# Four fp32 chunks ahead of the split weights, a second load queue, and roots by a GpSimd power

## The chip, the cores and the metric

The kernel runs on all 8 cores of one Trainium2 chip. Each pair of cores has one of four sequences of 256 tokens; both compute the first three layers for the whole sequence, and each then computes one half of the last stages. The metric is device time in microseconds (us) of the slowest core. TensorE is the matmul engine, VectorE, ScalarE and GpSimd are the other compute engines, SyncE issues DMAs.

## The reference, cut to what matters

```python
x = L0_attn_x                                     # 4 x 256 x 256
x = x + 0.5 * moe(layernorm(x))                   # first MoE
x = x + rope_attention(layernorm(x))
x = x + 0.5 * moe(layernorm(x))                   # second MoE, same weights
x = x + 0.5 * lora_moe(layernorm(x))
x = x + landmark_attention(layernorm(x))          # "mark"
x = x + 0.5 * lora_moe(layernorm(x))

def layernorm(x): return (x - mean(x)) / sqrt(var(x) + 1e-5)
def moe(x):
    scores = sigmoid(x @ gate_w.T)                # 16 experts, top 2 of 4 groups, top 4
    g = silu(x @ W1.T) * (x @ W3.T) * combine     # 16 experts of 176 hidden units, all computed
    return g @ W2.T + (silu(x @ Ws1.T) * (x @ Ws3.T)) @ Ws2.T   # and a shared one of 352
# landmarks: norm = |x|, mean vector over the sequence, its norm, and
# score = 0.7 * norm - 0.3 * dot(x, mean) / (norm * |mean| + 1e-6)
```

## The kernel before, in words

Hidden units are laid out in CH = 25 chunks of 128: three (SC) for the shared expert, 22 for the routed ones. A chunk's weights are 128 x 768 fp32 (two up matrices and one down matrix, 384 KB). Products that need accuracy are made from bf16 halves: a value is rounded to bf16 (its high half, `w_hi`, `xT_hi`) and the rest is its low half (`w_lo`, `xT_lo`). A product is then three bf16 products: high by high, high by low, low by high. So an up (two matrices, two halves of the contraction) is 12 matmul rows of 256 columns, and a down is 6.

SyncE loads x, the first constants with the identity (`cf[:, 0:FIRST]`), chunk 0, the gate's weights and the rest of the chunks into STAGES = 10 staging places; a load into a used place waits until the chunk there is split. In the first MoE the high half is made by ScalarE (L1267) and the low half by GpSimd in three parts a chunk (L1256, the order of `range(CH)`), except chunk 1, which VectorE splits. Semaphores `w_hi_done` and `w_lo_done` count them, and `is_split` waits for them. The halves stay in SBUF, and the second MoE uses them again.

TensorE runs `first_up` (chunk 0 by parts, with the gate's logits amid them), then for each chunk c `up(c)` and, from c = LAG = 6, `down(c - 6)`; after up(8) it transposes the routing weights (`comb`), and at the end it makes the six downs that are left. up(c) needs two of three low parts of chunk c, and the PSUM place of chunk c - 4 (`h_free`). ScalarE, in the order of its program, computes silu of chunk n + 4, rounds g of chunk n and splits a later chunk; VectorE computes the routing with the first `gated` products in between, then `combined`, `gated_low` and `gated`. Every engine works strictly in the order in which the program issues.

LayerNorm (`ln_vector`): VectorE takes mean and variance (`ln_var`), ScalarE the square root (`ln_scalar`, L260; its table of functions is loaded ahead of it), and VectorE takes the reciprocal, makes a Newton step (L242 to L249) and normalizes (L251). Meanwhile TensorE runs WARM_LN = 15 products that nobody reads (L267, `keep_warm`) ahead of the transposes of the normalized x (L276). In mark ScalarE takes the roots of the squared norms and of the mean's, and `landmarks` makes a Newton step on each (L989 to L1004) before it builds the score at L1005.

## Time and profile before

| | us |
|---|---|
| median of 3 runs | 211.12 (210.8 to 212.19) |
| the profiled execution, its own time | 211.04 |
| its span on the slowest core (core 3) | 209.2 |
| spans of the other cores | 207.6 to 208.9 |

| engine | busy us | share of the span |
|---|---|---|
| TensorE, matmuls | 189.5 | 91% |
| VectorE | 143.5 | 69% |
| ScalarE | 114.9 | 55% |
| GpSimd | 58.6 | 28% |

The span runs from the first to the last instruction; some 1.8 us of the execution's own time lie outside it. Matmul rows overlap, so a busy TensorE isn't one at its peak. The shares are means over stages; GpSimd's busy time lies nearly all in the first 60 us.

### The profile page before, as it was taken

The numbers are of one execution on the slowest core, as the hardware profiler recorded it, in microseconds if no ns is written. First come the engines' busy times: TensorE is split into PE (matmuls) and PEld (weight loads), VectorE is DVE, ScalarE is ACT, GpSimd is POOL, SyncE is SP. The second block draws the span as 40 slices with busy tenths as digits, with TensorE's granted clock in tenths as the row PEclk, the third lists the DMA queues.
The fourth block names the chain that finished last, engine by engine and source line by source line (L and its number), as shares of the span: only waits on it lengthen the run. The fifth ranks groups of instructions, "written<-read, shape, count | busy, mean of one in ns | idle before, by whom it ended". The sixth has DMA issues, their size and how long they took to land.

```text
span 209.2 us, 4306 instructions; the slowest of 8 cores (207.6 to 209.2 us)
## 1 busy us (share of the span) xinstructions
PE 189.5 (91%) x1612; PEld 143.3 (68%) x1612; DVE 143.5 (69%) x403; ACT 114.9 (55%) x254; POOL 58.6 (28%) x87
## 2 busy tenths in 40 slices
PE   7399799999999999897999999999999999797864
PEld 2178688888876454576559888888876747356542
DVE  3479969576677497998277755545567569888552
ACT  2576939667435258898346342332346235779540
POOL 0479999999950005000000000000000001610000
PEclk9758999999999999999699999999999999999988
DMA  4999986699000000000000000000000000000000
GB/s 91 287 295 338 334 216 177 181 291 297 21 0 3 0 2 0 3 0 3 0 2 3 0 3 0 3 2 3 0 0 0 3 0 0 2 3 0 5 0 25
DMA packets 4773, 13.55 MB, mean 65 GB/s; under 512 B 656, under 2 KB 1296, under 8 KB 4624
## 3 DMA queue, kind: packets, MB, share of 16 engines
q1 hardware_dynamic: 4752, 13.27, 21.6%
q8 instruction: 13, 0.21, 0.4%
q14 instruction: 8, 0.07, 0.1%
HBM read 13.14 MB, written 0.13 MB: 63 GB/s over the span
## 4 chain that ended last, share of the span: by engine, by line
PE 65%; DVE 16%; ACT 8%; POOL 3%; issue 3%; DMA 3%; SPq 1%; DVEq 0%; ACTq 0%
PE pp L473 30%; PE pp L508 14%; PE pp L267 6%; POOL w_lo L1256 3%; DVE scratch L632 3%; DVE nmax L626 3%; DMA scratch<-in_wall 3%; PE pp L1208 2%; ACT scratch L675 2%; PE pp L787 2%; ACT scratch L666 2%; PE pp L905 2%; PE pp L276 1%; PE pp L732 1%; PE pp L468 1%
## 5 line engine op out<-in xcount | busy, mean ns | idle before, releaser
L473 PE MATMUL pp<-xT_hi,w_hi 128*128 128x256 bf16 x200 | 55.2, 280 | 3.1 <-ACT xT_hi L422 1.7
L473 PE MATMUL pp<-xT_hi,w_lo 128*128 128x256 bf16 x200 | 55.1, 279 | 0.0
L473 PE MATMUL pp<-xT_lo,w_hi 128*128 128x256 bf16 x200 | 54.7, 279 | 0.0
L1256 POOL TENSOR_TENSOR w_lo<-scratch,w_hi 128x256 bf16<-128x256 f32 x72 | 50.1, 733 | 9.5 <-ACT w_hi L1267 9.5
L431 ACT ACTIVATE silu<-pp 128x256 f32<-128x256 f32 x50 | 19.0, 381 | 35.9 <-PE pp L473 35.9
L322 DVE TENSOR_TENSOR QKT<-silu,pp 128x256 f32<-128x256 f32 x44 | 18.4, 419 | 22.2 <-ACT silu L431 22.0
L508 PE MATMUL pp<-w_hi,ghi 128*128 128x256 bf16 x100 | 27.2, 272 | 0.8 <-DVE glo L334 0.8
L508 PE MATMUL pp<-w_hi,glo 128*128 128x256 bf16 x100 | 27.2, 272 | 0.0
L508 PE MATMUL pp<-w_lo,ghi 128*128 128x256 bf16 x100 | 27.2, 272 | 0.0
L334 DVE TENSOR_TENSOR glo<-g,ghi 128x256 bf16<-128x256 f32 x50 | 26.4, 528 | 0.4
L1131 POOL MEMSET V<- 128x16 bf16 x1 | 0.2, 168 | 92.1 <-DVE xTf L284 92.1
L440 ACT ACTIVATE ghi<-g 128x256 bf16<-128x256 f32 x50 | 20.5, 411 | 9.3 <-DVE g L327 7.0
L473 PEld LDWEIGHTS pp<-xT_hi,w_hi 128*128 128x128 bf16 x200 | 19.6, 100 | 7.5 <-ACT xT_hi L422 3.2
L267 PE MATMUL pp<-w_hi 128*128 128x512 bf16 x96 | 23.5, 379 | 0.0
L473 PEld LDWEIGHTS pp<-xT_hi,w_lo 128*128 128x128 bf16 x200 | 20.1, 100 | 2.8
L473 PEld LDWEIGHTS pp<-xT_lo,w_hi 128*128 128x128 bf16 x200 | 20.1, 101 | 2.6
L327 DVE TENSOR_TENSOR g<-QKT,pp 128x256 f32<-128x256 f32 x44 | 18.2, 413 | 4.6 <-PE pp L522 4.6
L1267 ACT ACTIVATE w_hi<-scratch 128x768 bf16<-128x768 f32 x24 | 20.0, 836 | 1.7 <-DMA scratch<-in_wall 1.7
L666 ACT ACTIVATE scratch<-pp,nmax 128x256 f32<-128x256 f32 (+1 forms) x48 | 17.5, 493 | 2.9 <-DVE nmax L626 2.9
L267 PEld LDWEIGHTS pp<-w_hi 128*128 128x128 bf16 x96 | 9.2, 98 | 8.8
L626 DVE TENSOR_REDUCE nmax<-pp 128x4 f32<-128x1024 f32 (+1 forms) x12 | 12.4, 1039 | 2.9 <-PE pp L732 2.9
L745 PE MATMUL pp<-cf,scratch 128*128 128x128 f32 x80 | 12.0, 278 | 1.6 <-DVE scratch L632 1.5
(182 smaller groups left out, 306.6 us busy)
## 6 DMA issues: line engine op xcount, KB each, us to landing
scratch<-in_wall SPq DMA_DIRECT2D x25, 384.0 KB, 7.2
wm<-in_wmisc SPq DMA_DIRECT2D x1, 2312.0 KB, 14.8
cf<-in_const_f SPq DMA_DIRECT2D x1, 353.0 KB, 6.4
x<-in_x SPq DMA_DIRECT2D x2, 128.0 KB, 2.2
cb<-in_const_bf SPq DMA_DIRECT2D x1, 224.0 KB, 6.5
out<-x_own SPq DMA_DIRECT2D x1, 128.0 KB, 1.7
cf<-in_const_f SPq DMA_DIRECT2D x1, 72.5 KB, 3.8
gate<-in_gate SPq DMA_DIRECT2D x1, 16.0 KB, 5.3
```

What stands on the lines that cost most here:

```text
L267: nc.tensor.matmul(ps, src[:, 0:P], src[:, P:P + 512], start=True, stop=True)
L322: nc.vector.tensor_tensor(u_s[n % (2 * SLOTS)], silu_s[n % SLOTS], h3(n), ALU.mult).then_inc(S["h_free"], 1)
L327: nc.vector.tensor_tensor(g_s[n % SLOTS], u_s[n % (2 * SLOTS)], psC, ALU.mult).then_inc(S["g"], 1)
L334: nc.vector.tensor_tensor(glo_s[s], g_s[n % SLOTS], ghi_s[s], ALU.subtract).then_inc(S["glo"], 1)
L431: nc.scalar.activation(silu_s[n % SLOTS], h1(n), ACT.Silu).then_inc(S["silu"], 1)
L440: nc.scalar.activation(ghi_s[n % G_SLOTS], g_s[n % SLOTS], ACT.Copy).then_inc(S["ghi"], 1)
L473: return nc.tensor.matmul((h1(c), h3(c))[m], w[:, at], xs[:, k * SEQ:(k + 1) * SEQ], start=first, stop=last, skip_group_check=(c == 0))
L508: mm = nc.tensor.matmul(psY[q], tile(g[s], q, P), w[:, at], start=(c == 0 and n == 0), stop=(c == CH - 1 and n == 2))
L626: nc.vector.tensor_reduce(m, src.rearrange("p a (c k) -> p a c k", c=2), axis=AX, op=ALU.max, negate=True).then_inc(S["nmax"], 1)
L666: e = nc.scalar.activation(Pr[q][:, (2 * a + c) * nk:(2 * a + c + 1) * nk], psS[q][:, a * 512 + c * nk:a * 512 + (c + 1) * nk], ACT.Exp, b ...
L1256: nc.gpsimd.tensor_tensor(w_lo[:, at], tile(w_stage[c % STAGES], m), w_hi[:, at], ALU.subtract).then_inc(w_lo_done, 1)
L1267: nc.scalar.activation(w_hi[:, c * CW:(c + 1) * CW], w_stage[c % STAGES], ACT.Copy).then_inc(w_hi_done, 1)
```

## The change

- The first four chunks (DIRECT) are multiplied in fp32 straight from their staging places: `up_direct` with the fp32 transposed x, 4 products of 256 columns, and `down_direct` with g as it is, 2 products. They take no rounding of g and no low half of it. Their halves are needed only by the second MoE: the order of splitting becomes SPLIT = 0, 1, 4, 5, ..., 24, 2, 3. They keep their staging places, so the others share six; VectorE waits for the last split before the rope stage, which writes into the same space.
- VectorE no longer splits chunk 1. ScalarE splits one chunk before and one after it makes `xT_hi`, then one behind each silu from silu(1), by `split(n)`.
- On TensorE three warm products, the gate's logits and up(0) to up(3) take the place of `first_up` and up(1) to up(3). down(0) to down(2) come at c = 3, 4 and 5.
- The first constants, chunk 0 and the gate's weights are issued by ScalarE; SyncE issues x and chunk 1 on.
- The roots of all six LayerNorms and the two of the landmarks become a power on GpSimd (`ln_pool`, exponents -0.5 and 0.5 from new constants); the square roots of ScalarE, their table loads and the Newton steps go. Warm products are 12 before each transpose (6 before the last, as before) and 12 at the start (11 before).
- The scaling of the mark queries' weights moves from `mark_pool` into `rope_pool`, next to it in GpSimd's order.

```diff
-EARLY = 4
-BY_VECTOR = 1
-WARM_LN = 15
-WARM_START = 11
+DIRECT = 4
+SPLIT = [0, 1, *range(DIRECT, CH), 2, 3]
+WARM_LN = 12
+WARM_START = 12
+WARM_WEIGHTS = 3
...
+        def stage(c):
+
+            return c if c < DIRECT else DIRECT + (c - DIRECT) % (STAGES - DIRECT)
+
+        def landed(eng, c):
+            eng.wait_ge(ld_w[stage(c)], 16 * (1 if c < DIRECT else (c - DIRECT) // (STAGES - DIRECT) + 1))
+
         def is_split(eng, c, part=3):
 
-            if c == BY_VECTOR:
-                eng.wait_ge(vector_split, 1)
-            else:
-                eng.wait_ge(w_lo_done, 3 * (c - (c > BY_VECTOR)) + part)
+            eng.wait_ge(w_lo_done, 3 * SPLIT.index(c) + part)
...
-            dve.wait_ge(ln_var, S.place + 1)
-
-            at = slice(0, n)
-            link(nc.vector.tensor_scalar(half_ve[:, at], variances(n), EPS, -0.5, ALU.add, ALU.mult))
+            nc.vector.tensor_scalar(var_eps[:, 0:n], variances(n), EPS, None, ALU.add).then_inc(ln_var, 1)
             dve.wait_ge(ln_root, S.place + 1)
-            link(nc.vector.reciprocal(ry[:, at], root[:, at]))
-            for q in range(n):
-                c = slice(q, q + 1)
-                link.free(nc.vector.scalar_tensor_tensor(rt[:, c], ry[:, c], ry[:, c], half_ve[:, c], ALU.mult, ALU.mult))
-            link.wait()
-            link(nc.vector.scalar_tensor_tensor(rstd[:, at], rt[:, at], 1.5, ry[:, at], ALU.add, ALU.mult))
...
+        def ln_pool(pool, S, n=NT):
+
+            pool.wait_ge(ln_var, S.place + 1)
+            nc.gpsimd.tensor_tensor(rstd[:, 0:n], var_eps[:, 0:n], c_("minus_half")[:, 0:n], ALU.pow).then_inc(ln_root, 1)
...
+            if direct:
+                take_xT(nc.vector.tensor_copy, dve, S, moe_psT, 0)
...
+                if SLOTS <= n < SLOTS + direct:
+                    dve.wait_ge(S["down"], n - SLOTS + 1)
...
-        def moe_scalar(act, S, split):
-
-            ln_scalar(act, S)
-            split(range(0, 1))
+        def moe_scalar(act, S, split=lambda n: None, direct=0):
             nc.scalar.preload_act_table(ACT.Sigmoid)
+            split(1)
...
+                take_xT(act_copy, act, S, moe_psT, 1)
             for k in range(KT):
+                if direct:
+                    act.wait_ge(S["xtf"], KT)
+                    nc.scalar.activation(tile(xT_hi, k, SEQ), tile(xTf, k, SEQ), ACT.Copy).then_inc(S["xhi"], 1)
+                    continue
...
             for n in range(SC):
                 silu(n + 1)
                 high(n)
-                split_for(n)
+                split(1)
             for n in range(SC + 1, SC + AHEAD):
                 silu(n)
-                split_for(n - 1)
+                split(1 + (n % 2))
             for n in range(SC, CH):
                 if n + AHEAD < CH:
                     silu(n + AHEAD)
                 high(n)
-                split_for(n + AHEAD - 1)
-
-        def moe_tensor(pe, S):
...
+            def up_direct(c):
+                landed(pe, c)
+                for k in range(KT):
+                    for m in range(2):
+                        at = slice(m * D + k * P, m * D + (k + 1) * P)
+                        mm = nc.tensor.matmul((h1(c), h3(c))[m], w_stage[stage(c)][:, at], tile(xTf, k, SEQ), start=(k == m == 0),
+                                              stop=(k == KT - 1), skip_group_check=True)
+                mm.then_inc(S["up"], 1)
+
+            def down_direct(c):
+                if c < SC:
+                    pe.wait_ge(S["h_free"], c + 1)
+                else:
+                    pe.wait_ge(S["g"], c - SC + 1)
+                for q in range(NT):
+                    mm = nc.tensor.matmul(psY[q], tile(g_s[c % SLOTS], q, P), w_stage[stage(c)][:, 2 * D:], start=(c == 0),
+                                          stop=False)
+                mm.then_inc(S["down"], 1)
...
-            first_up()
+            if direct:
+                keep_warm(WARM_WEIGHTS, src=zeros)
+                logits()
+                up(0)
+            else:
+                first_up()
             for c in range(CH):
                 if c:
                     up(c)
+                if direct and SC <= c < 2 * SC:
+                    down(c - SC)
                 if c == COMB_AT:
                     pe.wait_ge(S["comb"], 1)
                     for q in range(NT):
                         mm = nc.tensor.transpose(tile(psC, q, P), tile(comb, q, P), ident)
                     mm.then_inc(S["combT"], 1)
-                if c >= LAG:
+                if c >= LAG + (SC if direct else 0):
...
-            dve.wait_ge(S["roots"], 1)
-            link(nc.vector.reciprocal(newton, norm_))
-            link(nc.vector.tensor_tensor(newton, newton, sqn, ALU.mult))
-            link(nc.vector.tensor_tensor(norm_, newton, norm_, ALU.add))
...
+            dot_of(1)
             dve.wait_ge(S["roots"], 2)
-            link.free(nc.vector.reciprocal(newton_m, mnorm))
-            dot_of(1)
-            link.wait()
-            link(nc.vector.tensor_tensor(newton_m, newton_m, sqm, ALU.mult))
-            link(nc.vector.tensor_tensor(mnorm, newton_m, mnorm, ALU.add))
-            link(nc.vector.tensor_scalar(a, norm_, mnorm, 4 * SEQ * 1e-6, ALU.mult, ALU.add))
+            link(nc.vector.tensor_scalar(a, norm_, mnorm, SEQ * 1e-6, ALU.mult, ALU.add))
...
-            act.wait_ge(S["sq"], NT)
-            nc.scalar.activation(norm_, sqn, ACT.Sqrt).then_inc(S["roots"], 1)
...
+            nc.gpsimd.tensor_tensor(norm_, sqn, c_("half"), ALU.pow).then_inc(S["roots"], 1)
+            pool.wait_ge(S["sqm"], 1)
+            nc.gpsimd.tensor_tensor(mnorm, sqm, c_("half")[:, 0:1], ALU.pow).then_inc(S["roots"], 1)
...
-            sp.dma_start(cf[:, 0:FIRST], cf_in[:, 0:FIRST]).then_inc(ld_ident, 16)
-            for c in range(CH):
+            for c in range(1, CH):
                 if c >= STAGES:
-
-                    is_split(sp, c - STAGES)
-                sp.dma_start(w_stage[c % STAGES], wall_in[c]).then_inc(ld_w[c % STAGES], 16)
-                if c == 0:
-                    sp.dma_start(gate[:, :], gate_in).then_inc(ld_gate, 16)
+                    is_split(sp, c - (STAGES - DIRECT))
+                sp.dma_start(w_stage[stage(c)], wall_in[c]).then_inc(ld_w[stage(c)], 16)
...
+            pool.wait_ge(ld_ident, 16)
+            ln_pool(pool, moe[0])
+            for n, c in enumerate(SPLIT):
                 pool.wait_ge(w_hi_done, n + 1)
                 for m in range(3):
...
+            nc.scalar.dma_start(cf[:, 0:FIRST], cf_in[:, 0:FIRST]).then_inc(ld_ident, 16)
+            nc.scalar.dma_start(w_stage[0], wall_in[0]).then_inc(ld_w[0], 16)
+            nc.scalar.dma_start(gate[:, :], gate_in).then_inc(ld_gate, 16)
+            moe_scalar(act, moe[0], split, DIRECT)
...
+            moe_vector(dve, moe[0], lambda q: dve.wait_ge(ld_x[q], 16), direct=DIRECT)
+            is_split(dve, SPLIT[-1])
```

## Rows read from the trace of the kernel before

**Rows 1.** The chain that ended last, core 3: start us, us, what.
```profile
59.53 1.43 PE pp L473 x12
...
66.10 3.24 PE pp L267 x15
...
74.33 1.73 PE pp L909 x8
...
109.59 0.80 PE pp L468 x8
```

**Rows 2.** Timeline of GpSimd (POOL), core 3: start us, us, what, [idle before].
```profile
8.34 2.23 POOL L1256 TENSOR_TENSOR w_lo<-scratch,w_hi 128x256 bf16<-128x256 f32 x3 [7.92 <-ACT w_hi L1267]
...
18.50 41.54 POOL L1256 TENSOR_TENSOR w_lo<-scratch,w_hi 128x256 bf16<-128x256 f32 x60 [0.51 <-ACT w_hi L1267]
```

**Rows 3.** The same timeline, cores 5 and 1: the operation after the last split.
```profile
59.61 0.23 POOL L936 MEMSET V<- 128x32 bf16 x1
...
60.50 0.23 POOL L936 MEMSET V<- 128x32 bf16 x1
```

**Rows 4.** Windows, core 3: stretch, busy us and instructions by engine, PEclk, DMA share, GB/s.
```profile
5.00:10.00 5.00, 1.25 (x5) 0.65 (x4) 1.95 (x8) 2.81 (x4) 1.66 (x3) 0.74 0.97 280
10.00:15.00 5.00, 4.99 (x25) 3.84 (x26) 3.53 (x10) 3.43 (x5) 3.90 (x6) 0.50 1.02 305
```

**Rows 5.** Timeline of all engines, core 3, 0 to 16 us.
```profile
1.24 3.88 PE L267 MATMUL pp<-AQ 128*128 128x512 bf16 x11 [1.24 <-DVE AQ L1291]
...
2.07 0.43 SPq L1240 DMA_DIRECT2D scratch<-in_wall  x1
...
4.25 0.17 DVE L242 TENSOR_SCALAR lnt<-mv 128x2 f32<-128x2 f32 x1
...
6.65 0.73 DVE L251 TENSOR_SCALAR xn<-x,mv,lnt 128x256 f32<-128x256 f32 x2
...
7.21 1.13 PE L276 MATMUL pp<-cf,xn 128*128 128x128 f32 x4 [2.09 <-DVE xn L251]
7.42 0.84 ACT L1267 ACTIVATE w_hi<-scratch 128x768 bf16<-128x768 f32 x1 [1.65 <-DMA scratch<-in_wall]
...
11.74 1.73 PE L468 MATMUL pp<-gate,xTf 128*128 128x16 f32 x8
```

**Rows 6.** Groups of GpSimd's instructions by form, core 3: busy us, mean ns.
```profile
L1129 POOL TENSOR_SCALAR wm<-wm 128x512 f32<-128x512 f32 x1 | 1.9, 1931 | 0.0
...
L940 POOL TENSOR_TENSOR AK<-scratch,AK 128x512 bf16<-128x512 f32 x1 | 1.2, 1156 | 19.0 <-ACT AK L878 19.0
L1139 POOL TENSOR_TENSOR V<-kvf,V 128x128 bf16<-128x128 f32 x2 | 1.0, 540 | 1.1 <-ACT V L1062 1.1
...
L1131 POOL MEMSET V<- 128x16 bf16 x1 | 0.2, 168 | 92.1 <-DVE xTf L284 92.1
```

**Rows 7.** DMA issues: count, size of one, median us to landing.
```profile
scratch<-in_wall SPq DMA_DIRECT2D x25, 384.0 KB, 7.2
```

**Rows 8.** Timeline of VectorE, rope's LayerNorm and the last one.
```profile
67.61 0.17 DVE L242 TENSOR_SCALAR lnt<-mv 128x2 f32<-128x2 f32 x1
...
68.72 0.73 DVE L251 TENSOR_SCALAR xn<-x,mv,lnt 128x256 f32<-128x256 f32 x2
...
199.49 0.15 DVE L242 TENSOR_SCALAR lnt<-mv 128x1 f32<-128x1 f32 x1
...
200.46 0.41 DVE L251 TENSOR_SCALAR xn<-x_own,mv,lnt 128x256 f32<-128x256 f32 x1
```

**Rows 9.** Timeline of all engines in mark's landmarks.
```profile
175.20 0.19 ACT L1044 ACTIVATION_READ_ACCUMULATOR scratch<-pp 128x1 f32 x1
...
177.41 0.23 DVE L1005 TENSOR_SCALAR tsm<-tsm 128x2 f32<-128x2 f32 x1
...
178.41 0.68 POOL L1135 TENSOR_TENSOR AK<-kvf,AK 128x256 bf16<-128x256 f32 x1 [1.05 <-ACT AK L1052]
...
179.76 0.28 PE L702 MATMUL pp<-cb,AQ 128*128 128x128 bf16 x2
```

More of the change, by code:

```diff
@@ L74 @@
 CF = {}
-CF_N = _cols(CF, [("ident", P), ("eps", 1), ("lt4", NGRP * NGRP), ("ones", P), ("lt8", LE * LE), ("not_before", 2 * P),
+CF_N = _cols(CF, [("ident", P), ("minus_half", NT), ("half", NT), ("lt4", NGRP * NGRP), ("ones", P), ("lt8", LE * LE), ("not_before", 2 * P),
                   ("nonlocal", P), ("cos", 2 * 2 * HD), ("sin", 2 * 2 * HD), ("own", NT)])
@@ L118 @@
 ROPE_SEMS = LN_SEMS + CORE_SEMS + "qk v rot k_lo_first"
-MARK_SEMS = LN_SEMS + CORE_SEMS + "wq kv kvf q own x_own sq sqm mean roots spread rows near mask"
+MARK_SEMS = LN_SEMS + CORE_SEMS + "kv kvf q own x_own sq sqm mean roots spread rows near mask"
 LORA_SEMS = LN_SEMS + "logits hidden most exp hw hwT hwTs experts"
@@ L298, in build, with moe_vector @@
         h3 = lambda n: psH[n % SLOTS][:, SEQ:2 * SEQ]
-        def moe_vector(dve, S, ready, order=range(NT), split_high=lambda: None, split_low=lambda: None):
+        def moe_vector(dve, S, ready, order=range(NT), direct=0):
             ln_vector(dve, S, x, ready, order=order)
-            split_high()
-            for n, k in enumerate((1, 0)):
-                dve.wait_ge(S["tp"], k + 1)
-                if n:
-                    dve.wait_ge(S["xhi"], 1)
-                nc.vector.tensor_copy(tile(xTf, k, SEQ), moe_psT[k][:, 0:SEQ]).then_inc(S["xtf"], 1)
+            if direct:
+                take_xT(nc.vector.tensor_copy, dve, S, moe_psT, 0)
+            else:
+                for n, k in enumerate((1, 0)):
+                    dve.wait_ge(S["tp"], k + 1)
+                    if n:
+                        dve.wait_ge(S["xhi"], 1)
+                    nc.vector.tensor_copy(tile(xTf, k, SEQ), moe_psT[k][:, 0:SEQ]).then_inc(S["xtf"], 1)
             for k in range(KT):
@@ L422, in moe_scalar @@
                 nc.scalar.activation(tile(xT_hi, k, SEQ), moe_psT[k][:, 0:SEQ], ACT.Copy).then_inc(S["xhi"], 1)
-            split(range(1, EARLY))
+            split(1)
             act.wait_ge(S["logits"], 1)
@@ L426, in moe_scalar @@
             nc.scalar.preload_act_table(ACT.Silu)
-            split(range(EARLY, EARLY + 1))
             def silu(n):
@@ L433, in high @@
             def high(n):
+                if n < direct:
+                    return
                 if n < SC:
@@ L440, in high @@
                 nc.scalar.activation(ghi_s[n % G_SLOTS], g_s[n % SLOTS], ACT.Copy).then_inc(S["ghi"], 1)
-            def split_for(n):
-                split(range(EARLY + 1 + n + (n > 0), EARLY + 3 + n))
             silu(0)
@@ L456, in moe_scalar, with moe_tensor @@
                 high(n)
-                split_for(n + AHEAD - 1)
-        def moe_tensor(pe, S):
-            ln_tensor(pe, S, moe_psT, warm=WARM_LN if S.place else 0)
+                split(1)
+        def moe_tensor(pe, S, direct=0):
+            ln_tensor(pe, S, moe_psT, warm=0 if direct else WARM_LN)
             def logits():
@@ L491, in up @@
             def up(c):
+                if c < direct:
+                    return up_direct(c)
                 is_split(pe, c, 2)
+                if c == direct:
+                    pe.wait_ge(S["xlo"], KT)
                 if c >= SLOTS:
@@ L513, in down @@
                     mm.then_inc(S["down"], 1)
-            first_up()
+            if direct:
+                keep_warm(WARM_WEIGHTS, src=zeros)
+                logits()
+                up(0)
+            else:
+                first_up()
             for c in range(CH):
@@ L1251, in _ @@
         def _(pool):
-            for n, c in enumerate(c for c in range(CH) if c != BY_VECTOR):
+            pool.wait_ge(ld_ident, 16)
+            ln_pool(pool, moe[0])
+            for n, c in enumerate(SPLIT):
                 pool.wait_ge(w_hi_done, n + 1)
@@ L1326, in constants @@
     put(f, CF, "ones", np.ones(P))
-    put(f, CF, "eps", [EPS])
+    put(f, CF, "minus_half", [-0.5] * NT)
+    put(f, CF, "half", [0.5] * NT)
     for name, n in (("lt4", NGRP), ("lt8", LE)):
```

83 lines of the change are left out of this document (35 added, 48 removed).

## The prediction, made before the changed kernel was run

> **What bounds the kernel now.** I read the chain that ended last first. In the first MoE it is TensorE almost throughout, with the up products of chunk 24 from 59.53 and the last down ended at 66.10, where the warm products of the next stage begin [rows 1]. Taken alone this says that TensorE sets the pace. The timeline of GpSimd says something else: it splits 24 chunks, starting at 8.34, and after a last pause of 0.51 us it runs sixty pieces without a gap from 18.50 for 41.54 us, so to 60.04 [rows 2]. That is 2.077 us per chunk. TensorE's period is 12 up and 6 down rows, about 1.96 us. So both run side by side, TensorE catches up late, and chunk 24 waits for its low half: two of its three parts are there at 60.04 - 0.69 = 59.35, and its products begin at 59.53. On the other cores GpSimd is through between 59.6 and 60.5 as well; the first and last are shown [rows 3]. When GpSimd can split chunk 24 is what the first MoE's end hangs on. The windows show the third limit: TensorE's granted clock is at half (1.2 GHz) all through 10 to 15 us, and the DMA engines are full (0.97 and 1.02) from 5 to 15 [rows 4]. Ahead of that TensorE was busy for only 1.25 of the 5 us from 5 to 10 [rows 4]: the warm products end at 5.12, the transposes come from 7.21 to 8.34, and the next product waits for weights [rows 5]. The second MoE needs no split and is not touched. Outside the MoEs five LayerNorms lie on the path.
>
> **First MoE, the start.** All times are the profiled core's. Before, the root waits for the constants, the normalized x starts at 6.65, and transposes at 7.21 [rows 5]. After, the constants are issued first on the ScalarE queue. LayerNorm then is: variance plus eps at 4.25 + 0.17, 0.08 to GpSimd (the gap between ScalarE's and GpSimd's rows at 8.26 and 8.34), the power, 0.08 back, so x at about 4.6 plus the power. The power isn't in the trace. GpSimd's nearest rows: a memset of 16 columns 0.17 us, a two-input operation of 128 columns 0.54, of 512 columns 1.16, a one-input one of 512 columns 1.93 [rows 6]. The two-input pair gives (1.16 - 0.54)/384 = 1.6 ns per column and some 0.33 us fixed. For two columns of a harder function I take 0.45 us, with ends of 0.17 and 1.93. Then x starts near 5.05 and the transposes end near 6.2.
>
> The weights are later than that. Chunk 0 was issued at 2.07 and its rounding could start at 7.42 [rows 5]. Now it is second on its own queue, up to 0.9 us earlier, but x and chunk 1 move beside it on engines that are full, so I give it 7.0 (6.5 to 8.0). The Trainium skill, DMA: Bandwidth & Descriptors, section "Issuing engines are not separate DMA queues", says that a second issuing engine saves only issue time, as all share 16 DMA engines; by that rule the gain is at most the 0.9 us of earlier issue and x may lose what chunk 0 wins, and the full DMA share of the windows agrees. ScalarE rounds chunk 0 (0.84) before it copies its half of x transposed (0.38), since they stand in that order in its queue; so logits start at 8.3, and GpSimd starts chunk 0 at 7.9 and ends chunk 1 near 12.
>
> Logits are eight rows, 0.80 us at 2.4 GHz, 1.73 at 1.2 [rows 1, 5]. A direct up is 4 fp32 products of 256 columns, which is what the rope's last projection shows as 8 rows in 1.73 us [rows 1]; against 1.31 for twelve bf16 rows it costs 0.42 more. A direct down is half of it, 0.87 against 0.66. Four chunks add 4 x (0.42 + 0.21) = 2.5 us to TensorE at full clock.
>
> **First MoE, the new wait.** ScalarE rounds chunk 4 only behind silu(1), which waits for up(1). Two ups from 9.15 end at 12.6 at full clock, silu(1) and the rounding of 0.84 take 1.4 with their gaps and bring GpSimd to chunk 4 at 14.0: it idles 2 us. From there 20 chunks at 2.077 and two parts of chunk 24 (1.4 us) make 57.0 for up(24), against 59.53: 2.5 us gained. At 1.2 GHz logits and both ups take 1.73 + 6.92 and up(24) is at 61.4: 1.9 us lost. TensorE itself would be at up(24) at about 55.1: 12.6 + 4.33 (two direct ups, a down) + 20 ups of 1.31 + 3 direct downs of 0.87 + 14 downs of 0.66, which is 55.0, and the transposed routing weights. So its extra 2.5 us lie under GpSimd's pace. Chunks 2 and 3 come at GpSimd's end, 4.2 us for both, to about 61.9, before x is done at 63.6, so VectorE's new wait costs nothing; with the half clock it would be 66, still just covered. The loads now reuse six places instead of ten: a load waits for the split 6 chunks back, 12.5 us ahead of its own, and landing takes 7.2 us [rows 7]; covered. The load of chunk 24 is issued when chunk 18 is split, at 45.2; the large weights for rope (wm, 2.3 MB, 7.6 us at the windows' 305 GB/s) follow it and should be there by 61, rope wants them after 66. Four roundings on ScalarE and four subtractions on VectorE go; both wait on TensorE there, nothing gained. The routing follows the logits, which end at 9.1 instead of 13.47; TensorE wants its result only at 25, so nothing is gained there.
>
> Which clock? The low clock came after the idle stretches above. After the change warm products run to 5.5 or later, transposes follow at 5.6, three more products, logits at 8.3. Its idle time up to the logits falls from 3.8 us to about 1.5, so the high clock is likelier, but it is the slowest of eight cores that counts, and one of them may well have a spell at 1.2 GHz. I take 2.0 us gained.
>
> **The later LayerNorms.** In the rope's, VectorE's sum with eps starts at 67.61 and x at 68.72 [rows 8]. After: 67.61 + 0.17 + 0.08 + 0.45 + 0.08 = 68.39, 0.33 gained. Fifteen warm products end at 69.34, where the transposes start [rows 1]; twelve end 0.65 earlier, so they do not hold the gain back. The same holds for the second MoE's, the first lora's and mark's. The last one, of one tile, starts at 199.49 and x at 200.46: 0.21. Sum 4 x 0.33 + 0.21 = 1.5 us; at 0.17 us per power 2.9 (each at most 0.65), at 1.93 a loss of 5 x 1.15 = 5.8. The table loads lay under VectorE's work and give nothing.
>
> **Landmarks.** ScalarE's sum of squares of the mean ends at 175.39, and VectorE reaches the first joint operation of the score (L1005) at 177.41, behind Newton steps and two dots [rows 9]. After, two dots of some 0.42 put it at 176.4: 0.9 to 1.0 gained there. GpSimd's root of the mean must be done by 176.4 and starts at 175.5, so it holds up to 0.8 us of power. But queries and keys end in parallel, GpSimd's second low key at 179.09, when queries' transposes had run from 179.76. So 0.6 of it comes through.
>
> **Sum.** 211.04 (the profiled execution's own time, span 209.2; the median is 211.12) - 2.0 - 1.5 - 0.6 = 206.9 us. A measurement tells about 1% (2.1 us) from no change.
>
> **Rivals.**
> (a) Half clock through logits and the first two ups on the slowest core: -2.0 becomes +1.9, so 210.8. For it: once down, the clock stayed at half all through the window from 10 to 15 [rows 4]. Against: the shorter idle.
> (b) The other side: the power is dear. It sits between VectorE's two steps of every LayerNorm. At the dearest row, 1.93 us, five LayerNorms lose 5.8, landmarks give nothing, the first MoE keeps its 2.0 as chunk 0 covers it: 214.8. It decides from 0.78 + 2.6/5 = 1.3 us per power; 1% is lost from 0.78 + 4.1/5 = 1.6.
> (c) GpSimd's first operation starts late. Its first work in the trace is at 8.34, so any start-up is hidden now. If x came only at 8.34 + 0.45 + 0.08 = 8.9, x transposed is there at 10.5, two ups end at 14.8, up(24) is at 59.2 and 0.3 is gained: 208.6. The Trainium skill, GPSIMD Engine Reference, section 2.1, puts the first call into freshly loaded code at about 6 us; by that x would start near 7.3, about half of this case; no row of this trace shows it.
> (d) All goes well: full clock and a power of 0.25 us: -2.5 - 2.5 - 0.8 gives 205.2.
> (e) The split order moves nothing, as TensorE and not GpSimd bounds: then the fp32 work counts in full. 2.5 us more against a start 4 us earlier is 1.5 gained: 207.4, inside the forecast's range.
>
> **Chances.** Forecast with (e) 0.50, (d) 0.12, (a) 0.15, (c) 0.12, (b) 0.08 with half of it past 1% slower, something unnamed 0.03. Leaving out the dearer half of (b) and the tail of (d), the range is 204.8 to 210.9; the forecast alone has 206.0 to 208.3. Faster by over 1% (below 209.0): forecast, (d), most of (c) 0.09 and little of (a) 0.02: 0.72. Within 1%: 0.21. Slower: 0.07.
>
> **What would show it.** GpSimd's split of chunk 0 near 7.9, of chunk 4 near 14.0 with an idle of 2 us ahead of it that ScalarE's w_hi ends, 60 pieces in 41.5 us, up(24) near 57, eight rows per direct up in 1.7 us. The power's mean on GpSimd, and x 0.3 us earlier after each sum with eps. It is wrong if GpSimd's wait for chunk 4 is over 4 us, if chunk 0 lands after 8, or if a power takes over 1.3 us.

## The result, and the profile after

| | us |
|---|---|
| changed kernel, median of 5 runs | 215.31 (214.0 to 226.99) |
| kernel before, median of 5 runs beside them | 212.19 (210.8 to 212.45) |
| ratio | 1.0171, 95% interval 1.0108 to 1.0234 |
| span of the profiled execution, slowest core (core 2) | 213.2 |
| spans of the other cores | 206.0 (core 3) to 211.7 |

The change was forecast to gain 4 us and loses about 3 to 4. In some executions, above all of kernels that load x first, two to eight of the cores run at a granted clock of 0.81 from about 13 to 14 us on and the time is 225 us or more; such executions count in the medians but are left out of the ratios, except where it is said.

The page's engine lines and its DMA issues, the kernel after. The last number of an issue is the median from issue to landing.

```profile
PE 195.1 (92%) x1573; PEld 145.6 (68%) x1580; DVE 132.6 (62%) x367; ACT 102.7 (48%) x236; POOL 65.1 (31%) x98
...
scratch<-in_wall ACTq DMA_DIRECT2D x1, 384.0 KB, 5.8
...
x<-in_x SPq DMA_DIRECT2D x2, 128.0 KB, 4.0
```

The same line of the kernel before:

```profile
x<-in_x SPq DMA_DIRECT2D x2, 128.0 KB, 2.2
```

Over all cores it is 2.2 to 3.0 us before and 2.9 to 4.3 after. VectorE does 11 us less and the kernel is slower. The first thing that differs is x, whose load nobody changed. The chain that ended last, core 2, answers to [rows 1]:

```profile
1.15 5.22 DMA x<-in_x
...
13.37 9.60 PE pp L483 x32
...
63.28 1.43 PE pp L475 x12
...
66.90 3.45 PE pp L535 x27
70.35 0.02 issue
```

up(24) starts at 63.28 where it was 59.53 [rows 1], and the first MoE ends at 70.35 where it was 66.10: 4.25 us lost. The chain now begins with the load of x. The timeline of core 2, all engines, answers to [rows 5]:

```profile
1.25 4.52 PE L262 MATMUL pp<-AQ 128*128 128x512 bf16 x12 [1.25 <-DVE AQ L1307]
...
3.47 0.43 DVE L237 BATCH_NORM_STATS2 stats<-x 128x6 f32<-128x256 f32 x1 [2.28 <-DMA x<-in_x]
...
6.39 0.43 DVE L237 BATCH_NORM_STATS2 stats<-x 128x6 f32<-128x256 f32 x1 [2.50 <-DMA x<-in_x]
...
6.93 0.84 ACT L1292 ACTIVATE w_hi<-scratch 128x768 bf16<-128x768 f32 x1 [3.52 <-DMA scratch<-in_wall]
7.14 0.17 DVE L242 TENSOR_SCALAR lnt<-mv 128x2 f32<-128x2 f32 x1
7.46 0.70 POOL L255 TENSOR_TENSOR lnt<-lnt,cf 128x2 f32<-128x2 f32 x1 [7.03 <-DVE lnt L242]
...
8.19 1.42 DVE L245 TENSOR_SCALAR xn<-x,mv,lnt 128x256 f32<-128x256 f32 x2 [0.89 <-POOL lnt L255]
...
11.64 1.73 PE L470 MATMUL pp<-gate,xTf 128*128 128x16 f32 x8
...
13.21 9.76 PE L483 MATMUL pp<-xTf,scratch 128*128 128x256 f32 x32
...
17.00 0.38 ACT L434 ACTIVATE silu<-pp 128x256 f32<-128x256 f32 x1 [2.10 <-PE pp L483]
...
19.55 0.38 ACT L434 ACTIVATE silu<-pp 128x256 f32<-128x256 f32 x1 [2.16 <-PE pp L483]
19.83 0.83 ACT L1292 ACTIVATE w_hi<-scratch 128x768 bf16<-128x768 f32 x1
```

Read it downward. The first half of x is there at 3.47, the second only at 6.39. The step with eps is at 7.14 (4.25 before), and the normalizing of x starts at 8.19. The warm products ended at 5.77, so TensorE idled for 3.3 us until the transposes at 9.09. Logits take 1.73 us, their duration at half clock [rows 5]. silu(1) starts at 19.55, and only behind it ScalarE rounds chunk 4, at 19.83. GpSimd, core 2 and then core 3, answers to [rows 2]:

```profile
8.12 2.02 POOL L1276 TENSOR_TENSOR w_lo<-scratch,w_hi 128x256 bf16<-128x256 f32 x3
12.55 1.92 POOL L1276 TENSOR_TENSOR w_lo<-scratch,w_hi 128x256 bf16<-128x256 f32 x3 [2.41 <-ACT w_hi L1292]
20.74 47.36 POOL L1276 TENSOR_TENSOR w_lo<-scratch,w_hi 128x256 bf16<-128x256 f32 x69 [6.27 <-ACT w_hi L1292]
```

```profile
9.57 1.93 POOL L1276 TENSOR_TENSOR w_lo<-scratch,w_hi 128x256 bf16<-128x256 f32 x3 [0.81 <-ACT w_hi L1292]
14.58 47.34 POOL L1276 TENSOR_TENSOR w_lo<-scratch,w_hi 128x256 bf16<-128x256 f32 x69 [3.08 <-ACT w_hi L1292]
```

GpSimd waits 6.27 us for chunk 4 on core 2, and then runs 23 chunks without a pause at 2.06 us each, so all of this is still missing at chunk 24. On core 3 it waits 3.08 us and starts at 14.58. The windows, core 2 and then core 3, answer to [rows 4] and say why the two differ:

```profile
5.00:10.00 5.00, 1.55 (x7) 0.67 (x6) 2.26 (x6) 0.84 (x1) 2.54 (x4) 0.83 0.97 289
10.00:15.00 5.00, 5.00 (x18) 3.99 (x17) 2.45 (x8) 3.32 (x6) 2.06 (x4) 0.50 1.00 307
15.00:20.00 5.00, 5.00 (x17) 4.05 (x15) 1.90 (x14) 0.83 (x3) 0.00 (x0) 0.65 0.45 163
```

```profile
5.00:10.00 5.00, 3.54 (x21) 2.15 (x20) 2.38 (x8) 2.84 (x6) 3.15 (x5) 1.00 0.92 281
10.00:15.00 5.00, 5.00 (x25) 4.41 (x24) 4.52 (x21) 2.82 (x5) 1.92 (x4) 1.00 0.99 305
15.00:20.00 5.00, 5.00 (x32) 4.25 (x31) 4.49 (x11) 3.22 (x6) 5.00 (x9) 1.00 0.67 222
```

Core 3, on which the second half of x came at 4.45, keeps the full clock, and its direct ups (timeline) are faster than core 2's:

```profile
9.65 7.15 PE L483 MATMUL pp<-xTf,scratch 128*128 128x256 f32 x32
```

The four direct ups take 7.15 us against 9.76, so 1.79 each at full clock. The other six cores look like core 2 (chunk 4 at 18.3 to 20.0). Core 3's span is 206.0; the forecast of 206.9, less the 1.8 us outside the span, is 205.1. The metric takes the slowest core, and on that x is late.

After the first MoE, rows of core 2 that answer to [rows 8] and [rows 9]:

```profile
72.11 0.17 DVE L242 TENSOR_SCALAR lnt<-mv 128x2 f32<-128x2 f32 x1
73.09 0.74 DVE L245 TENSOR_SCALAR xn<-x,mv,lnt 128x256 f32<-128x256 f32 x2 [0.82 <-POOL lnt L255]
...
175.34 0.17 DVE L242 TENSOR_SCALAR lnt<-mv 128x2 f32<-128x2 f32 x1
...
179.96 0.23 DVE L1033 TENSOR_SCALAR tsm<-tsm 128x2 f32<-128x2 f32 x1
...
182.99 0.29 PE L736 MATMUL pp<-cb,AQ 128*128 128x128 bf16 x2
...
203.14 0.15 DVE L242 TENSOR_SCALAR lnt<-mv 128x1 f32<-128x1 f32 x1
203.98 0.41 DVE L245 TENSOR_SCALAR xn<-x_own,mv,lnt 128x256 f32<-128x256 f32 x1 [0.69 <-POOL lnt L255]
```

The power on GpSimd, core 2 (by form, busy us and mean ns):

```profile
L255 POOL TENSOR_TENSOR lnt<-lnt,cf 128x2 f32<-128x2 f32 x5 | 3.5, 700 | 98.9 <-DVE lnt L242 98.9
L255 POOL TENSOR_TENSOR lnt<-lnt,cf 128x1 f32<-128x1 f32 x1 | 0.6, 574 | 16.7 <-DVE lnt L242 16.7
```

At 72.11 instead of 67.61 the rope's LayerNorm is 4.50 us late, the last one 203.14 - 199.49 = 3.65, the span 213.2 - 209.2 = 4.0: the stages between gave back 0.85, and 0.35 was lost again behind the last LayerNorm.

### The profile page after: what moved, and what is told of

Read it like the earlier page. It is cut to its first block, busy times and chain, and to the rows that moved or that the text cites. A ratio compares the mean times of both kernels' runs of the same rounds, so it can differ in the third digit from the quotient of the medians.

```text
span 213.2 us, 4174 instructions; the slowest of 8 cores (206.0 to 213.2 us)
## 1 busy us (share of the span) xinstructions
PE 195.1 (92%) x1573; PEld 145.6 (68%) x1580; DVE 132.6 (62%) x367; ACT 102.7 (48%) x236; POOL 65.1 (31%) x98
## 4 chain that ended last, share of the span: by engine, by line
PE 70%; DVE 15%; ACT 6%; issue 3%; DMA 2%; POOL 2%; SPq 0%; ACTq 0%; DVEq 0%; POOLq 0%
PE pp L475 29%; PE pp L535 13%; PE pp L483 5%; PE pp L262 3%; DVE scratch L666 3%; PE pp L821 3%; DVE nmax L660 3%; DMA x<-in_x 2%; PE pp L271 2%; PE pp L1230 2%; ACT scratch L709 2%; ACT scratch L700 2%; PE pp L938 2%; POOL lnt L255 2%; PE pp L493 2%
## 5 line engine op out<-in xcount | busy, mean ns | idle before, releaser
L475 PE MATMUL pp<-xT_hi,w_hi 128*128 128x256 bf16 x184 | 50.0, 273 | 0.3
L475 PE MATMUL pp<-xT_hi,w_lo 128*128 128x256 bf16 x184 | 49.8, 273 | 0.0
L475 PE MATMUL pp<-xT_lo,w_hi 128*128 128x256 bf16 x184 | 49.6, 273 | 0.0
L255 POOL TENSOR_TENSOR lnt<-lnt,cf 128x2 f32<-128x2 f32 (+1 forms) x6 | 4.1, 679 | 115.6 <-DVE lnt L242 115.6
L535 PE MATMUL pp<-w_hi,ghi 128*128 128x256 bf16 x92 | 25.0, 272 | 1.3 <-DVE glo L334 1.3
L535 PE MATMUL pp<-w_hi,glo 128*128 128x256 bf16 x92 | 25.1, 272 | 0.0
L334 DVE TENSOR_TENSOR glo<-g,ghi 128x256 bf16<-128x256 f32 x46 | 23.4, 508 | 0.4
L262 PE MATMUL pp<-w_hi 128*128 128x512 bf16 x77 | 20.9, 399 | 0.6 <-issue 0.4
L475 PEld LDWEIGHTS pp<-xT_lo,w_hi 128*128 128x128 bf16 x184 | 18.0, 98 | 2.4
L475 PEld LDWEIGHTS pp<-xT_hi,w_lo 128*128 128x128 bf16 x184 | 18.0, 98 | 2.1
## 6 DMA issues: line engine op xcount, KB each, us to landing
wm<-in_wmisc SPq DMA_DIRECT2D x1, 2312.0 KB, 11.3
```

The costliest lines, as they stand in the source:

```text
L262: nc.tensor.matmul(ps, src[:, 0:P], src[:, P:P + 512], start=True, stop=True)
L334: nc.vector.tensor_tensor(glo_s[s], g_s[n % SLOTS], ghi_s[s], ALU.subtract).then_inc(S["glo"], 1)
L475: return nc.tensor.matmul((h1(c), h3(c))[m], w[:, at], xs[:, k * SEQ:(k + 1) * SEQ], start=first, stop=last, skip_group_check=(c == 0))
L535: mm = nc.tensor.matmul(psY[q], tile(g[s], q, P), w[:, at], start=(c == 0 and n == 0), stop=(c == CH - 1 and n == 2))
```

## The experiments

Theory A: chunk 0 beside x on the full DMA engines makes x late; TensorE idles and falls to half clock (such a stretch is called a spell below); silu(1) is late, and chunk 4 stands behind it; GpSimd carries the delay to the end. Rivals: the late x alone, without the clock; ScalarE's order alone; the roots; the phases of the later stages. "x done" below is the first new x behind the first MoE; it is at 65.4 to 66.3 on the cores of the kernel before and at 64.2 to 70.4 on those of the changed one.

### Parts of the change in the kernel before

Roots only (with the moved scaling, and Newton steps and table loads out; the rest as before):

```diff
-            nc.scalar.activation(root[:, 0:n], variances(n), ACT.Sqrt, ...)
+            nc.gpsimd.tensor_tensor(rstd[:, 0:n], var_eps[:, 0:n], c_("minus_half")[:, 0:n], ALU.pow)
```

> The kernel before with the roots alone changed: all LayerNorm roots and the two of the landmarks by a power on GpSimd, no Newton steps, no square-root tables; splits, queues and warm products as before. The power lasts 0.70 us in the changed kernel's trace, so from the sum with eps to the normalized x it is 0.17 + 0.08 to 0.15 + 0.70 + 0.04 = 0.98 to 1.06 against 1.11. Theory A: five LayerNorms gain 0.05 to 0.1 each, the landmarks 0.3 to 0.6: 0.5 to 1 us faster than before, same within the measurement. Rival D (the power or its wait costs more than the trace of the changed kernel lets see): 1 us or more slower.

Measured: 209.6, ratio 0.9946 (0.9912 to 0.998), a little more than the 0.5 to 1 us expected. The second queue only:

```diff
-            sp.dma_start(cf[:, 0:FIRST], ...)      # chunk 0 and gate likewise
+            nc.scalar.dma_start(cf[:, 0:FIRST], ...)
+            nc.scalar.dma_start(w_stage[0], ...)
+            nc.scalar.dma_start(gate[:, :], ...)
```

> The kernel before with the queue alone changed: first constants, chunk 0 and the gate's weights issued by ScalarE, ahead of its table load. Theory A: the second half of x is read 1 to 2 us later (4.5 to 6.7), while chunk 0 lands near 6.5, so the transposes start about 1 us later, but GpSimd's first split starts about 0.7 us earlier, and GpSimd sets the end of the first MoE: 0 to 1 us either way on the whole. Rival E (the late x is not from the queue): x is read as before, at 3.4 to 4.8.

Measured: 211.74, ratio 1.0033 (1.002 to 1.0047). The two halves of x on core 1, timeline of VectorE:

```profile
3.21 0.43 DVE L231 BATCH_NORM_STATS2 stats<-x 128x6 f32<-128x256 f32 x1 [2.02 <-DMA x<-in_x]
...
5.76 0.43 DVE L231 BATCH_NORM_STATS2 stats<-x 128x6 f32<-128x256 f32 x1 [2.13 <-DMA x<-in_x]
```

The queue alone makes x late (second half at 4.6 to 7.4), so it is not the fp32 chunks. In the old order this costs 0.3%: there ScalarE rounds chunks 0, 2, 3 and 4 ahead of the first silu, and GpSimd has four chunks to split before it can wait for one. Roots with only the constants on ScalarE's queue:

```diff
-            sp.dma_start(cf[:, 0:FIRST], ...)
+            nc.scalar.dma_start(cf[:, 0:FIRST], ...)
```

> The kernel before with the roots by a GpSimd power (measured alone as 209.6, 0.5% under before) and of the queue change only the first constants on ScalarE's queue: chunk 0 and the gate's weights stay on SyncE behind x. If it is the 384 KB of chunk 0 beside x that makes x late, and not the second queue itself, the second BATCH_NORM_STATS starts before 4.5 us on all cores, as in the kernel before, and the time is 209 to 209.8, as with the roots alone or 0.3 better. If any load on a second queue delays x, it starts after 4.5 and the time is 210 or more.

Measured: 209.93, ratio 0.9949 (0.9927 to 0.997), x landed in 2.5 us on four cores and in 2.6 to 3.3 on the others. So it is the 384 KB of chunk 0 (with the gate's weights) beside x, not a second queue as such. The constants' move brings nothing.

### One link at a time in the changed kernel

Chunk 4 ahead of silu:

```diff
+            if direct: split(1)
             silu(0)
+            if direct: split(1)
             for n in range(SC):
```

> The changed kernel, with ScalarE rounding chunk 4 ahead of silu(0) and chunk 5 ahead of silu(1), so that GpSimd does not wait for the first two ups. Theory A: GpSimd runs on from chunk 1 to chunk 4 near 14 to 15 us instead of 18 to 21, and TensorE, whose fp32 ups run at half clock, becomes the bound: the last up moves only some 1.2 us on the slowest core, so the time falls by 1 to 1.5 us. Rival B (the order is the loss by itself): the last up follows GpSimd, 5 to 6 us earlier, and the time falls to about 210.

Measured: 212.93, ratio 1.0089 (1.0064 to 1.0115). Core 0, GpSimd:

```profile
11.29 1.92 POOL L1280 TENSOR_TENSOR w_lo<-scratch,w_hi 128x256 bf16<-128x256 f32 x3 [2.42 <-ACT w_hi L1296]
14.57 47.01 POOL L1280 TENSOR_TENSOR w_lo<-scratch,w_hi 128x256 bf16<-128x256 f32 x69 [1.36 <-ACT w_hi L1296]
```

Its wait is down to 1.36 us (chunk 4 at 14.6 to 16.4 on all cores), but x is done only at 65.7 to 68.6: the half clock, until 14 to 19 us, is still there, and with GpSimd out of the way TensorE's own delay shows. The order alone is therefore not the loss. Next the clock, in the changed kernel again:

```diff
-WARM_START = 12
+WARM_START = 18
```

> The changed kernel with 18 warm products at the start instead of 12, so that TensorE works until 7.6 us, when x has come; the loads are as in the changed kernel, so x comes as late. Theory A (the late x is only the first link; what costs is the half clock that follows it from 8 to 16 us): the half clock is gone or shorter on most cores, the direct ups take 7 us instead of 9, GpSimd starts chunk 4 two us earlier (17 to 18) and x after the first MoE is at 66.5 to 68.5 instead of 68.3 to 70.4: 213. Theory B (the clock falls because the weights and x come late, whatever the warm products do): the spell stays and the time is 215.

Measured: 212.14, ratio 1.0017 (0.9976 to 1.0058). The windows of core 1:

```profile
5.00:10.00 5.00, 4.79 (x21) 2.20 (x19) 2.01 (x8) 1.69 (x4) 2.53 (x4) 1.00 0.96 286
10.00:15.00 5.00, 5.00 (x27) 4.48 (x27) 4.46 (x19) 3.53 (x7) 2.20 (x4) 1.00 1.01 298
```

x is as late on this core as in the changed kernel (second half at 5.96; 5.61 there), yet TensorE is busy nearly all through and keeps its clock; so do five others. On these six GpSimd reaches chunk 4 at 14.6 to 16.1 and x is done at 63.9 to 65.7. On core 0 a short spell was left (x done at 66.94). On core 3 x came last (7.58), the clock fell from 12 to 19 us, chunk 4 came at 21.06, x was done at 70.48, and this core is the slowest (210.7). A second half of x at 5.2 to 6.3 is no loss against the kernel before if the clock holds. The time is better than the 213 expected, and one core still decides it. Fifteen warm products ahead of the later transposes:

```diff
-WARM_LN = 12
+WARM_LN = 15
```

> The changed kernel with 15 warm products ahead of each transpose instead of 12; the first MoE is as in the changed kernel. Theory 1 (the twelve warm products end before the transposes can start, and TensorE's clock falls later in the first lora): the half clock in the first lora (162 to 170 us of the changed kernel on cores 0, 3, 4, 5, 6) goes, and the distance from the first lora's to the landmark stage's variance-plus-eps step is 10.2 us on all cores instead of 11.3 on five; the end comes 0.5 to 1.5 us earlier on those cores, and on the slowest core, which had no such spell, not at all: 214 to 215. Theory 2 (the spell has nothing to do with the warm products but with the phase of the stage): the distances stay, 215. In both the first MoE ends where it did, between 68.3 and 70.4 us.

Measured: 214.51, ratio 1.0186 (1.0148 to 1.0225). The projection of the first lora on core 0, the changed kernel and then this one:

```profile
165.77 5.45 PE L1230 MATMUL pp<-wm,xTf 128*128 128x8 f32 x24 [0.30 <-DVE xTf L279]
```

```profile
167.72 3.78 PE L1230 MATMUL pp<-wm,xTf 128*128 128x8 f32 x24 [0.30 <-DVE xTf L279]
```

The distance between the two LayerNorms around the first lora is 11.3 us on five cores of the changed kernel and 10.2 on all eight here (10.4 before the change). So three warm products saved cost 1.1 us on these cores, but not on the slowest, and the time hardly moves. Both edits (chunk 4 early, 15 warm):

> The changed kernel with both of two edits: ScalarE rounds chunk 4 ahead of silu(0) and chunk 5 ahead of silu(1), and 15 warm products ahead of each transpose. The two act in different stages. If they add up, with 212.9 us measured for the first alone, the end is 0 to 1 us earlier: 212 to 212.9, and no half clock in the first lora. If the spell in the first lora is not from the warm products, it is 212.9 again.

Measured: 210.89, ratio 1.0011 (0.9993 to 1.003). That is over 1 us under the 212 to 212.9 expected; no run shows why.

What decides the clock at the start can be read across these kernels. In five profiled executions (the changed kernel twice, chunk 4 early, 15 warm, and both) x has chunk 0 beside it and 12 warm products ahead. The four cores that used the second half of x at 4.45 to 4.79 us kept the full clock; the 36 others, from 4.84 on, all had a spell.

### x ahead of chunk 0

```diff
-            nc.scalar.dma_start(w_stage[0], ...)
-            nc.scalar.dma_start(gate[:, :], ...)
-            for c in range(1, CH):
+            for c in range(CH):                    # SyncE, behind x; gate behind chunk 0
```

> The changed kernel, with chunk 0 and the gate's weights issued by SyncE again, behind x (the first constants stay on ScalarE's queue). Theory A (x lands late because chunk 0 is moved beside it, and with it comes the spell of half clock): the second half of x is read at 3.4 to 4.8 us on all cores instead of 4.5 to 6.7, the normalized x starts some 1.9 us earlier, GpSimd gets to chunk 4 two to four us earlier on most cores, and the time falls by 2 to 4 us from the changed kernel's 215, to 211 to 213. Rival B (the new order on ScalarE, chunk 4 behind silu(1), is the loss by itself): x is earlier but GpSimd still waits over 5 us for chunk 4, and the time stays within 1 us of the changed kernel's. Rival C (both queues share the same engines, so what x wins chunk 0 loses): chunk 0 lands after 8 and the first up starts no earlier.

Measured: 228.05 where 211 to 213 was expected, all five executions at 0.81 on four to eight cores. Once more, with the changed kernel beside it:

> The changed kernel with chunk 0 and the gate's weights on SyncE's queue behind x, once more, beside the changed kernel itself. If the clock of 0.81 belonged to the chip or the moment, this gives a time at full clock: on the two undisturbed cores of the first run x after the first MoE was at 63.1 and 65.7 and the spans were 204.2 and 207.7, so 208.5 to 210.5, 5 to 6 us under the changed kernel. If it belongs to the order of loads, most executions are above 225 again while the changed kernel's are not.

> The changed kernel unchanged, on the same chip as the two others: 214 to 216, with the half clock from 8 to 16 us on most cores and x after the first MoE at 68 to 70. If it is nearer 212 here, part of the 4 us lies in the chip and not in the kernel.

Measured: 226.33 (all six at 0.81), and 214.99 for the changed kernel, ratio 1.0184 (1.0076 to 1.0292). With chunk 4 early:

> The same with chunks 4 and 5 rounded ahead of silu(0) and silu(1). With x early and the clock kept, silu(1) comes at 12 to 13 us and GpSimd's wait for chunk 4 is 2 to 3 us as predicted; rounding chunk 4 earlier takes at most 1 us of it, since chunk 4 must land as well: 0 to 1 us under the kernel with x alone, 208 to 210. If ScalarE's order were the whole cause of the loss, the gain would be the 3 us it gave in the changed kernel.

Measured: 226.28, again all six. Both expectations of a time near 209 missed, and these times say nothing of theory A, but in each of the two profiled executions the cores 4 to 7 kept full clock. There, without and with chunk 4 early, GpSimd reached chunk 4 at 14.0 to 14.9 and at 13.0 to 15.5, and x was done at 63.1 to 64.5 and at 62.3 to 64.7. Without that edit, on core 4, in a kernel that differs from the changed one only in the place of chunk 0 and the gate's weights:

```profile
14.04 47.53 POOL L1278 TENSOR_TENSOR w_lo<-scratch,w_hi 128x256 bf16<-128x256 f32 x69 [1.85 <-ACT w_hi L1294]
```

So moving these loads back takes away the late x, the spell and GpSimd's long wait together, and with x early ScalarE's order costs nothing that these cores show. The kernel with x ahead and three edits (18 warm products at the start, 15 later, chunk 4 early):

> The three edits together with chunk 0 and the gate's weights back on SyncE's queue behind x (the edit that alone brought x by 4 us on all cores and then ran at a clock of 0.81 on most cores, 228.1). If the 0.81 clock follows from the dense first MoE itself, it appears here too: 220 or more in most executions. If it was that chip or that order, x after the first MoE is at 63 on all cores and the time 207 to 208.5.

Measured: 208.69, ratio 0.9903 (0.9867 to 0.9939), x done at 62.7 to 64.4 on all cores, no 0.81 in four executions. Then again on another chip, and without the edit that rounds chunk 4 early:

> The best kernel so far (chunk 0 behind x on SyncE's queue, 18 and 15 warm products, chunks 4 and 5 rounded ahead of silu(0) and silu(1)), once more with more rounds: 208.1 to 209, ratio 0.987 to 0.993, x after the first MoE at 62.5 to 64.5 us on all cores. If its first time was a chance of that chip, 209.5 or more.

> The same without the ScalarE edit: chunk 4 is rounded behind silu(1) as in the changed kernel. If the late x and the half clock were the whole cause of the loss, GpSimd's wait for chunk 4 is about the 2 us of the prediction, as chunk 4 lands late anyway, x after the first MoE is at 63 to 65 and the time within 0.5 us of the best kernel's. If ScalarE's order costs something of its own, GpSimd reaches chunk 4 one us or more later and the time is 209.3 or more.

Measured: 227.19 (ratio 1.0758, 1.0708 to 1.0808) and 228.31, at 0.81 in all 7 and 8 executions. Two cores of the first, core 7 at 0.81 and core 0 at full clock, from 20 to 40 us:

```profile
20.00:40.00 20.00, 20.00 (x143) 16.36 (x142) 12.62 (x29) 12.30 (x24) 20.00 (x31) 0.81 0.74 197
```

```profile
20.00:40.00 20.00, 20.00 (x177) 17.53 (x175) 13.81 (x33) 13.67 (x28) 20.00 (x30) 1.00 0.77 204
```

The expectation of 208.1 to 209 missed, and so did that of the second. Of the second, core 0 had full clock and shows the prediction's picture (x early, clock full, chunk 4 behind silu(1)), with 18 warm products:

```profile
4.73 0.70 POOL L255 TENSOR_TENSOR lnt<-lnt,cf 128x2 f32<-128x2 f32 x1 [4.30 <-DVE lnt L242]
7.86 4.23 POOL L1278 TENSOR_TENSOR w_lo<-scratch,w_hi 128x256 bf16<-128x256 f32 x6 [2.43 <-ACT w_hi L1294]
14.11 47.35 POOL L1278 TENSOR_TENSOR w_lo<-scratch,w_hi 128x256 bf16<-128x256 f32 x69 [2.01 <-ACT w_hi L1294]
```

### The links together, chunk 0 still beside x

Chunk 4 early as above, and more warm products:

```diff
-WARM_LN = 12
-WARM_START = 12
+WARM_LN = 15
+WARM_START = 18      # second kernel: 22
```

> The changed kernel with three edits: 18 warm products at the start, 15 ahead of each later transpose, and chunks 4 and 5 rounded ahead of silu(0) and silu(1). Alone they measured 212.1, 214.5 and 212.9 against 215.3 for the changed kernel. Theory A (first-MoE loss = late x, then half clock, then chunk 4 behind silu(1); each edit cuts one link) gives x after the first MoE at 63 to 65.5 on cores that keep the clock, 66.5 to 68 on one whose x comes last, no half clock in the first lora, and 208.5 to 210.5. If the links cover the same time, as two of them did in the trace of the pair without the 18 products, it is 210.9, the pair's time.

> The same with 22 warm products at the start instead of 18, which end at about 8.9 us at full clock. Theory A: the core whose x comes last keeps its clock as well, at the cost of transposes that wait up to 1.5 us where x came early; x after the first MoE within 63.5 to 65.5 on all cores, 207.5 to 209.5. Rival: the fall of the clock isn't set by idle time at all but by when the weights arrive, and one or two cores fall as before: 210 or more. With so dense a start the 0.81 clock that the kernel with x ahead showed on most cores may appear too: 220 or more.

Measured: 210.42 over ten executions, three of them at 0.81 (228 to 230 us) and six undisturbed ones at 208.1 to 210.9, ratio 0.9922 (0.9883 to 0.996), half clock left on four cores; and 209.03, ratio 0.9911 (0.9872 to 0.9951), no 0.81, half clock left on one core for 3 us, x done at 62.8 to 65.0. The second once more:

> The kernel with chunk 0 still on ScalarE's queue, 22 warm products at the start, 15 later, and chunks 4 and 5 rounded early, once more with more rounds: 208 to 210, ratio 0.985 to 0.996. It is the fastest that has not shown the clock of 0.81 in any of 10 executions; if it does so here, as the kernel with x ahead did on its second set, the time is 225 or more.

Measured: 209.35, ratio 0.9912 (0.9881 to 0.9943), full clock through the first MoE's start on all eight cores, x done at 63.0 to 64.6, spans 203.6 to 205.3. It is 0.9% under the kernel before, measured beside it, and under both sets of the changed kernel (215.31 and 214.99), so it is the one I would keep; the roots alone are worth some 0.5% of that. TensorE on core 2 shows the start, with warm products up to 7.58 and the transposes at 7.81:

```profile
1.25 6.33 PE L262 MATMUL pp<-AQ 128*128 128x512 bf16 x22 [1.25 <-DVE AQ L1311]
7.81 0.30 PE L271 MATMUL pp<-cf,xn 128*128 128x128 f32 x1 [0.24 <-DVE xn L245]
...
9.43 1.05 PE L474 MATMUL pp<-gate,xTf 128*128 128x16 f32 x8
10.33 7.15 PE L487 MATMUL pp<-xTf,scratch 128*128 128x256 f32 x32
```

The control, the roots and 18 warm products in the old order:

> The kernel before with the roots by power (209.6) and 18 warm products at the start instead of 11. A control for what the half clock costs in the old order: there GpSimd splits three chunks before TensorE needs the fourth, and chunk 24 waits for GpSimd. Theory A: the half clock from 10 to 15 us costs nothing there, since GpSimd ends at the same time: 209.3 to 209.9. Rival (the half clock costs TensorE time that it never gets back): the clock is full and the kernel gains 1 to 2.5 us, 207.2 to 208.6.

Measured: 209.99, ratio 0.996 (0.9935 to 0.9984). Cores with and without the spell end the first MoE alike (x done at 65.1 to 66.1 with it, 65.4 to 66.8 without). In the old order the half clock is free; in the new one it is not.

## Why the prediction was wrong, by its steps

**What bounds the kernel.** Held: GpSimd's pace carries a delay at chunk 4 to chunk 24. The prediction's formula, chunk 4 reached plus 20 chunks plus two parts, gives 20.74 + 41.5 + 1.4 = 63.7 on core 2; up(24) started at 63.28.

**First MoE, the start. The step that failed: "x at about 4.6 plus the power", so x near 5.05.** It took the step with eps at 4.25 as in the kernel before. The prediction said that x moves beside chunk 0 on full engines and that "x may lose what chunk 0 wins", but charged the loss to chunk 0's time alone and put the delay of x at nothing. Chunk 0 came as forecast (rounded from 6.93, forecast 7.0). It is x that paid: 4.0 us to landing instead of 2.2, the step with eps at 7.14, and x normalized from 8.19. The Trainium skill, DMA: Bandwidth & Descriptors, section "Issuing engines are not separate DMA queues", has the transfers of all issuing engines interleave on the same 16 DMA engines; the trace agrees, with 2.2 us become 4.0.

**Which clock.** Here the second half of the mistake follows from the first. An idle of 1.5 us up to the logits was forecast; with the late x it was 3.3 us ahead of the transposes alone, and seven of eight cores were at half clock from 10 us or before. Rival (a) had the half clock, priced at +1.9, but not the late x; on the slowest core that came on top, and the first MoE's term, forecast as -2.0, measured +4.25. The experiment with 18 warm products shows the clock to be the larger share: on six cores with x nearly as late (second half at 5.2 to 6.3), x done came at 63.9 to 65.7, and on the seven cores with a spell in the changed kernel at 67.8 to 70.4. The kernel before had a spell too, on all its cores but one, and the control shows that there it cost nothing: what is new is that GpSimd's feed hangs on TensorE's second up after two chunks.

**The new wait.** Forecast 2 us and chunk 4 at 14.0; measured 6.27 and 20.74. With x early and full clock it was 2.01 and 14.11 with 18 warm products and 1.85 and 14.04 with 12; on the undisturbed cores of these two executions x was done at 63.1 to 64.5, some 2 us ahead of the kernel before. So the -2.0 was right for cores whose x is not late. An execution of either kernel with all cores at full clock is not on record, so no run shows what time the changed kernel would reach without the late x. "It is wrong if GpSimd's wait for chunk 4 is over 4 us" is what happened.

**Rivals (c), (b) and (e).** GpSimd's first power took 0.70 us, at 5.51 us on core 3, like the later ones. The Trainium skill, GPSIMD Engine Reference, section 2.1, gives about 6 us for a first call into freshly loaded code; the trace shows none of it here. Rival (b) decides from 1.3 us; the power took 0.70 instead of 0.45. Rival (e), TensorE and not GpSimd as the bound, shows only in the kernel with chunk 4 early, where GpSimd's wait is cut and the clock is still at half.

**Later LayerNorms.** Sign right, size not: eps step to x is 0.98 us where it was 1.11 [rows 8], 0.13 and not 0.33 gained. From LayerNorm to LayerNorm, on cores without a spell, rope went from 36.65 to 36.43, the second MoE from 55.41 to 55.24, the first lora from 10.40 to 10.20: 0.2 each. That twelve warm products "do not hold the gain back" was true, but with fifteen the same distances are as short (36.4, 55.2 and 10.2 on cores without a spell), so leaving three out gained nothing, and it let the clock fall in the first lora on five cores, 1.1 us each, which the prediction did not have.

**Landmarks.** VectorE reaches the score 179.96 - 175.34 = 4.62 us behind the eps step, where it was 6.06; queries' transposes 7.65 where it was 8.41 [rows 9]: 0.76 gained, the LayerNorm's 0.13 in it. The whole stage, on cores without a spell in it, went from 28.12 to 27.14 us, so 0.98; forecast 0.6 and 0.33. Only core 7 of the changed kernel shows that; on the others, as on core 2 with half clock from 199 us, a spell takes part of it again. All roots together gained 1.4 us in the kernel before (209.6 against 210.97), where 2.1 was forecast.

What stays open: why kernels that load x first so often run at 0.81. Four kernels with that order of loads, in six sets, did it in 32 of 36 executions, and the four without it were one set; 18 warm products at the start don't prevent it, as the same kernel's second set shows. The changed kernel and its variants with chunk 0 beside x did it in 6 of 63.

## What to carry to other kernels

When a load is moved to another queue beside one that is needed first, charge the delay to the load needed first: here the 16 engines were full (0.97 and 1.00), and x took 4.0 us instead of 2.2. Then ask what TensorE does while it waits for the first result, since here it paid the wait again in clock, and an order in which GpSimd's work hangs on its result carried the delay to the end. Filling the wait with products that nobody reads (18 for 12: 212.1) was worth at least as much here as the reordering of ScalarE (212.9), and together with the 15 later ones they turned the loss into a gain of 0.8 to 0.9%.
